# CIN tower on one core: a second pair of half-wide chunks at the end, and the last layer's weights cast later

## The chip, the cores and the metric

The kernel runs on one core of one Trainium2 chip. The metric is device time in microseconds (us) of one execution; of several executions the median counts. The engines of the core are PE (TensorE, matrix products), DVE (VectorE), ACT (ScalarE), POOL (GpSimd) and SP, which here only issues transfers. Each runs its own list of instructions in order and waits on semaphores that the others raise.

## The reference, cut to what matters

For each of 512 samples, 32 embedding rows of 16 numbers are looked up in 32 tables. A "compressed interaction network" of three layers follows, then a small dense network. All is in fp32.

```python
e = stack([tbl_0[ids[:, 0]], ..., tbl_31[ids[:, 31]]], axis=1)    # 512 x 32 x 16
x0 = h = e
for i in range(3):
    z = (x0[:, :, None, :] * h[:, None, :, :]).reshape(B, F * G, E)
    y = relu(einsum('oc,bce->boe', W[i], z) + b[i])                # 128 outputs
    x_keep, h = (y[:, :64], y[:, 64:]) if i < 2 else (y, y)
    xs.append(x_keep)
z = sum(concatenate(xs, axis=1), axis=2)                           # 512 x 256
h = relu(concatenate([z, dense_ctx], axis=1) @ W_top1 + b_top1)
h = relu(h @ W_top2 + b_top2)
return h @ W_top3
```

## The kernel before, in words

Columns are pairs (sample, embedding position). They are handled in **chunks**: 512 columns is a whole chunk (32 samples), 256 a half-wide one. `chunk_lookups` (L55) gives the list: two half-wide chunks, then 15 whole ones, so 17, numbered 0 to 16. Everything below exists once per chunk `c`.

Layer 0 has products of embedding pairs; PE multiplies them by `w0` in `layer0(c)` (L571, here **L0(c)**). Layers 1 and 2 have 2048 products per column, in eight **units** k = 0 to 7 of two 128-row tiles each; PE does them in `cross(layer, c)` (L623, here **cross(layer,c)**). DVE makes each unit with one elementwise product. By the table `KINDS = "PPDSSPSD"` three units (0, 1, 5) are plain fp32, which PE runs in two passes. The other five are split into a rounded high part and a remainder (high x high weights, high x low weights, low x high weights, each at one pass): ACT casts the high part (`z_high`, L710), and the low part is a subtraction, on POOL for kind S (`z_low`, L358; units 3, 4, 6) and on DVE for kind D (L478; units 2, 7). In layer 2 of the last chunk all five are POOL's. The weights of layers 1 and 2 are split the same way once: ACT casts `w_high` (`make_w_high`, L724, five pieces), DVE subtracts `w_low` (`make_w_low`, L506, five pieces).

PE's order is cross(1,0), L0(1), cross(2,0), cross(1,1), L0(2), cross(2,1), and so on: the next chunk's layer 0 stands between a chunk's layers 1 and 2. It fills the time in which ACT takes cross(1,c)'s result out of PSUM (`evacuate_h`, `evacuate_kept`, `turn_h`: seven or eight small ACT instructions) and DVE makes the first unit of layer 2 from it. After the last chunk's layer 1 there is no further chunk, and PE does there the first products of the dense network (`top_dense`, `top_first`, L643 and L649) for all samples but the last chunk's. Behind cross(2, last) come an evacuation, a sum on DVE, `top_last`, and the rest of the dense network.

PE waits before cross(2,0) until all pieces of `w_low` of layer 2 are there (L686). In ACT's list `make_w_high(2)` stands behind the high parts of cross(1,0) and ahead of `make_rest_high(1)`, the cast that L0(1)'s last product and POOL's `make_rest_low(1)` wait for, and ahead of the evacuations of cross(1,0) (L834 to 844). In DVE's list `make_w_low(2)` stands behind `make_layer0(1)` and ahead of layer 2 of chunk 0 (L550 to 558).

POOL's list (L392 to 416) is: the three lows of cross(1,c), the low of the rest rows of chunk c+1, some of the gathers of a later chunk (eight indirect transfers for a whole chunk, four for a half-wide one), the three lows of cross(2,c), again some gathers. Ahead of the last chunk it also makes two dense pieces (L363), and inside it `top1_low` (L375).

SP's list (L306 to 322) issues for each chunk: the store of gathered rows (`store_x0`), their rotated copies for layer 0 (`load_rot`), the repeated copies for layers 1 and 2 (`load_xrep`, eight transfers). At chunk 1 the two transfers of layer 2's weights (L314, L315) stand between `load_rot(1)` and `load_xrep(1)`.

## Time and profile before

| what | value |
|---|---|
| median of 3 runs | 500.84 us (500.59 to 501.01) |
| the profiled execution's own time | 501.61 us |
| its span in the trace | 499.8 us |
| PE busy | 481.5 us, 96% |
| DVE, ACT, POOL busy | 438.3, 383.8, 381.6 us |
| PE's share of the chain that ended last | 85% |
| PE's wait for the rest rows of chunk 1 | 4.2 us |

The profiled execution lies 0.77 us above the median, and 1.8 us of its time lie outside the span. The chain that ended last goes back from the last instruction to what released it, step by step; an engine with 85% of it is the one that the time is made of, and the other 15% are the places where it stood still or waited.

### The profile page before, as it was taken

The numbers are of one execution on the slowest core, as the hardware profiler recorded it, in microseconds if no ns is written. First come the engines' busy times: TensorE is split into PE (matmuls) and PEld (weight loads), VectorE is DVE, ScalarE is ACT, GpSimd is POOL, SyncE is SP. The second block draws the span as 40 slices with busy tenths as digits, with TensorE's granted clock in tenths as the row PEclk, the third lists the DMA queues.
The fourth block names the chain that finished last, engine by engine and source line by source line (L and its number), as shares of the span: only waits on it lengthen the run. The fifth ranks groups of instructions, "written<-read, shape, count | busy, mean of one in ns | idle before, by whom it ended". The sixth has DMA issues, their size and how long they took to land.

```text
span 499.8 us, 5385 instructions
## 1 busy us (share of the span) xinstructions
PE 481.5 (96%) x1669; PEld 306.5 (61%) x1669; DVE 438.3 (88%) x440; ACT 383.8 (77%) x549; POOL 381.6 (76%) x258
## 2 busy tenths in 40 slices
PE   5759999999999999999999999999999999999988
PEld 2448765666666665666566665656666666656762
DVE  2459899999999999999999999999999999999820
ACT  2459889888796969887896969788887969698632
POOL 6658697979879797979789797979798797648560
PEclk9997999999999999999999999999999999999998
DMA  4868591908365562909174663819082644702000
GB/s 143 224 172 233 128 232 44 245 20 210 79 178 118 149 149 80 218 14 267 19 195 102 169 129 120 178 42 251 16 232 57 191 106 141 155 1 84 1 0 0
DMA packets 25502, 63.59 MB, mean 127 GB/s; under 512 B 7105, under 2 KB 12641, under 8 KB 21634
## 3 DMA queue, kind: packets, MB, share of 16 engines
q1 hardware_dynamic: 21378, 62.20, 48.4%
q0 software_dynamic: 4096, 1.06, 1.8%
q8 instruction: 13, 0.21, 0.2%
q14 instruction: 15, 0.12, 0.1%
HBM read 61.66 MB, written 1.57 MB: 127 GB/s over the span
## 4 chain that ended last, share of the span: by engine, by line
PE 85%; POOL 7%; DMA 3%; ACT 2%; issue 1%; SPq 1%; POOLq 0%; DVE 0%; ACTq 0%
PE y L618 30%; PE y L608 14%; PE y L595 14%; PE y L597 14%; PE y L580 10%; POOL z_low L358 3%; POOL gathered L340 3%; DMA w_plain<-w 2%; PE h1a L695 1%; PE y L586 1%; SPq L304 1%; PE h1b L695 1%; DMA gathered<-table,idx 1%; POOLq L115 0%; ACT h1b L790 0%
## 5 line engine op out<-in xcount | busy, mean ns | idle before, releaser
L358 POOL TENSOR_TENSOR z_low<-z_whole,z_high 128x1024 fp32r<-128x1024 f32 (+1 forms) x104 | 233.5, 2280 | 57.0 <-ACT z_high L710 56.7
L618 PE MATMUL y<-z_plain,w_plain 128*128 128x512 f32 (+1 forms) x408 | 177.9, 572 | 1.8 <-ACT kept L707 1.6
L340 POOL DMA_INDIRECT gathered<-table,idx x128 | 121.5, 949 | 34.5 <-issue 32.7
L595 PE MATMUL y<-z_high,w_high 128*128 128x512 f32 (+1 forms) x340 | 141.7, 420 | 0.9 <-ACT z_high L710 0.9
L710 ACT ACTIVATE z_high<-z_whole 128x1024 fp32r<-128x1024 f32 (+1 forms) x104 | 103.0, 1007 | 37.6 <-DVE z_whole L451 35.8
L597 PE MATMUL y<-z_high,w_low 128*128 128x512 f32 (+1 forms) x340 | 128.3, 380 | 0.0
L618 PEld LDWEIGHTS y<-z_plain,w_plain 128*128 128x128 f32 x408 | 77.7, 192 | 69.4 <-issue 63.9
L608 PE MATMUL y<-z_low,w_high 128*128 128x512 f32 (+1 forms) x340 | 104.2, 418 | 1.5 <-POOL z_low L358 1.5
L608 PEld LDWEIGHTS y<-z_low,w_high 128*128 128x128 f32 x340 | 61.2, 188 | 28.2 <-issue 14.3
L595 PEld LDWEIGHTS y<-z_high,w_high 128*128 128x128 f32 x340 | 64.6, 190 | 21.2 <-ACT z_high L710 5.2
L478 DVE TENSOR_TENSOR z_low<-z_psum,z_high 128x1024 fp32r<-128x1024 f32 (+1 forms) x66 | 75.9, 1151 | 1.2 <-ACT z_high L710 1.2
L597 PEld LDWEIGHTS y<-z_high,w_low 128*128 128x128 f32 x340 | 64.5, 190 | 18.6 <-issue 7.2
L710 ACT ACTIVATE z_high<-z_psum 128x1024 fp32r<-128x1024 f32 (+1 forms) x66 | 64.2, 972 | 5.1 <-DVE z_psum L451 2.3
L580 PE MATMUL y<-z_plain,w_sb 128*128 128x512 f32 (+1 forms) x136 | 57.8, 567 | 1.4 <-DVE z_plain L439 1.4
L451 DVE TENSOR_TENSOR z_plain<-xrep,h1a 128x1024 f32<-128x1024 f32 (+1 forms) x34 | 37.8, 1154 | 17.8 <-ACT h1a L707 17.8
L707 ACT ACTIVATE h1a<-y,bias_sb 64x512 f32<-64x512 f32 (+1 forms) x34 | 21.3, 626 | 30.1 <-PE y L608 29.6
L451 DVE TENSOR_TENSOR z_whole<-xrep,h1b 128x1024 f32<-128x1024 f32 (+1 forms) x35 | 40.3, 1151 | 1.7 <-POOL z_low L358 1.7
L451 DVE TENSOR_TENSOR z_plain<-xrep,h0a 128x1024 f32<-128x1024 f32 (+1 forms) x34 | 38.9, 1148 | 2.5 <-DMA xrep<-x_rows 2.4
L580 PEld LDWEIGHTS y<-z_plain,w_sb 128*128 128x128 f32 x136 | 25.5, 189 | 25.3 <-issue 23.8
L790 ACT ACTIVATE h0b<-kept 32x512 f32<-32x512 f32 (+1 forms) x68 | 38.6, 568 | 1.7
L790 ACT ACTIVATE h1b<-h_flat 32x512 f32<-32x512 f32 (+1 forms) x68 | 38.5, 566 | 1.6
L451 DVE TENSOR_TENSOR z_whole<-xrep,h0b 128x1024 f32<-128x1024 f32 (+1 forms) x34 | 39.0, 1148 | 0.0
(88 smaller groups left out, 458.4 us busy)
## 6 DMA issues: line engine op xcount, KB each, us to landing
xrep<-x_rows SPq DMA_DIRECT2D x120, 256.0 KB, 7.7
rot<-x_rows SPq DMA_DIRECT2D x30, 512.0 KB, 5.7
rot<-x_rows SPq DMA_DIRECT2D x19, 256.0 KB, 2.9
gathered<-table,idx POOLq DMA_INDIRECT x128, 4.3
xrep<-x_rows SPq DMA_DIRECT2D x16, 128.0 KB, 5.5
rest_rot<-x_rows SPq DMA_DIRECT2D x15, 128.0 KB, 2.1
w_staging<-w SPq DMA_DIRECT2D x2, 640.0 KB, 5.0
xrep<-top SPq DMA_DIRECT2D x2, 512.0 KB, 4.2
```

Of the source, the lines that this page charges most:

```text
L340: nc.gpsimd.indirect_dma_start(out=gathered[:, u, q * EMB:(q + 1) * EMB], out_offset=None, in_=table, in_offset=bass.IndirectOffsetOnAxis( ...
L358: nc.gpsimd.tensor_tensor(out=z_low[:, no % SPLIT_RING, :, 0:n], in0=z_whole[:, whole_no[layer, c, k] % WHOLE_RING, :, 0:n], in1=z_high[:, ...
L451: return nc.vector.tensor_tensor(out=to, in0=rows_of(xrep[:, c % 2, :, :], at, UNIT, n).rearrange("p (t n) -> p t n", t=UNIT), in1=h[layer ...
L478: nc.vector.tensor_tensor(out=z_low[:, no % SPLIT_RING, :, 0:n], in0=z_psum[:, psum_no[layer, c, k] % PSUM_RING, :, 0:n], in1=z_high[:, no ...
L580: last = nc.tensor.matmul(acc[:, 0:n], w0_sb[:, UNIT * k + t, :], z_plain[:, no % PLAIN_RING, t, 0:n], start=k + t == 0, stop=False)
L595: nc.tensor.matmul(y_of(layer, c)[:, 0:n], w_high[layer][:, j, t, :], z_high[:, no % SPLIT_RING, t, 0:n], start=False, stop=False)
L597: nc.tensor.matmul(y_of(layer, c)[:, 0:n], w_low[layer][:, j, t, :], z_high[:, no % SPLIT_RING, t, 0:n], start=False, stop=False)
L608: last = nc.tensor.matmul(y_of(layer, c)[:, 0:cols[c]], w_high[layer][:, j, t, :], z_low[:, no % SPLIT_RING, t, 0:cols[c]], start=False, s ...
L618: last = nc.tensor.matmul(y_of(layer, c)[:, 0:cols[c]], w_plain[layer][:, j, t, :], z_plain[:, no % PLAIN_RING, t, 0:cols[c]], start=k + t ...
L707: return nc.scalar.activation(dst, src, ACT.Relu, bias=bias)
L710: return nc.scalar.activation(dst, src, ACT.Copy)
L790: nc.scalar.activation(h[layer][1][SPREAD * g:SPREAD * (g + 1), 0:n], flat[at:at + SPREAD, :], ACT.Copy).then_inc(h_ready[layer][1], 1)
```

## The change

Two edits. `chunk_lookups` now ends with two half-wide chunks too: 2 half-wide, 14 whole, 2 half-wide, so 18 chunks numbered 0 to 17; chunk 16 and chunk 17 share the samples of the old chunk 16. And the cast of layer 2's weights moves: on ACT behind the evacuations of cross(1,0), on DVE behind the first two units of layer 2 of chunk 0, and SP waits for these weights to land before it issues `load_xrep(1)`.

```diff
 def chunk_lookups(batch):
 
-    return 2 * [LOOKUPS // 2] + (batch // QUARTER // LOOKUPS - 1) * [LOOKUPS]
+    half = 2 * [LOOKUPS // 2]
+    return half + (batch // QUARTER // LOOKUPS - 2) * [LOOKUPS] + half
...
                     sp.dma_start(w_plain[2][:], w2[:, 0:PLAINS]).then_inc(w_loaded[2], 16)
+                    sp.wait_ge(w_loaded[2], 32)
                 load_xrep(c)
...
                     if k == 0 and layer == 1 and c:
                         make_last_low(2, c - 1)
+                    if k == 1 and layer == 2 and c == 0:
+                        make_w_low(2)
...
                     sum_kept2(c - 1)
-                else:
-                    make_w_low(2)
                 if c + 1 == chunks:
...
-                if c == 0:
-                    make_w_high(2)
                 if c + 1 < chunks:
                     make_rest_high(c + 1, (0, 1, 2))
...
                 turn_h(1, c)
+                if c == 0:
+                    make_w_high(2)
                 for j, k in enumerate(SPLIT_UNITS):
```

ACT's list around the evacuation of cross(1,0), before (`w2_high` are the cast weights, `rest_parts` the rest rows of chunk 1, `h1a`, `h1_flat`, `kept01`, `h1b` the evacuation):

```order
L710 ACTIVATE z_high<-z_psum 128x2x256
L710 ACTIVATE w2_high<-w_staging 128x256 x5
L710 ACTIVATE rest_parts<-rest_whole 32x256 x3
L707 ACTIVATE h1a<-y1,bias_sb 64x256 x2
L707 ACTIVATE h1_flat<-y1,bias_sb 64x256
L707 ACTIVATE kept01<-y1,bias_sb 64x256
L790 ACTIVATE h1b<-h1_flat 32x256 x4
L710 ACTIVATE z_high<-z_psum 128x2x256
```

and now:

```order
L712 ACTIVATE z_high<-z_psum 128x2x256
L712 ACTIVATE rest_parts<-rest_whole 32x256 x3
L709 ACTIVATE h1a<-y1,bias_sb 64x256 x2
L709 ACTIVATE h1_flat<-y1,bias_sb 64x256
L709 ACTIVATE kept01<-y1,bias_sb 64x256
L792 ACTIVATE h1b<-h1_flat 32x256 x4
L712 ACTIVATE w2_high<-w_staging 128x256 x5
L712 ACTIVATE z_high<-z_psum 128x2x256
```

The five casts of the weights moved past the casts of the rest rows and past the whole evacuation, and stand now directly ahead of the first high part of layer 2.

DVE's list at the start of layer 2 of chunk 0, before and now (`z_plain<-xrep,h1a` are units 0 and 1, `z_psum<-xrep,h1a` is unit 2):

```order
L439 TENSOR_TENSOR z_plain<-rot,h1b 128x2x256
L509 TENSOR_TENSOR w2_low<-w_staging,w2_high 128x256 x5
L451 TENSOR_TENSOR z_plain<-xrep,h1a 128x2x256 x2
L451 TENSOR_TENSOR z_psum<-xrep,h1a 128x2x256
L451 TENSOR_TENSOR z_whole<-xrep,h1a 128x2x256
```

```order
L441 TENSOR_TENSOR z_plain<-rot,h1b 128x2x256
L453 TENSOR_TENSOR z_plain<-xrep,h1a 128x2x256 x2
L513 TENSOR_TENSOR w2_low<-w_staging,w2_high 128x256 x5
L453 TENSOR_TENSOR z_psum<-xrep,h1a 128x2x256
L453 TENSOR_TENSOR z_whole<-xrep,h1a 128x2x256
```

Units 0 and 1 are now made ahead of the low parts of the weights, unit 2 and all behind it after them.

PE's list behind the last products of cross(1,16), before (layer 1 of the last, whole chunk) and now (layer 1 of the first of the two half-wide chunks):

```order
L608 MATMUL y1<-z_low,w1_high 128x512 x6
L646 MATMUL z_psum<-dense_parts,top1d_parts 128x512 x2
L646 MATMUL h0a<-dense_parts,top1d_parts 128x512
L646 MATMUL h0b<-dense_parts,top1d_parts 128x512
L658 MATMUL z_psum<-sums_high,top1_high 128x480 x2
```

```order
L610 MATMUL y1<-z_low,w1_high 128x256 x6
L582 MATMUL y0<-z_plain,w0_sb 128x256 x4
L588 MATMUL y0<-rest_parts,w_rest_parts 128x256
L620 MATMUL y1<-z_plain,w2_plain 128x256 x4
L597 MATMUL y1<-z_high,w2_high 128x256
```

Where the dense network's first products stood, there is now a half-wide L0(17) and then cross(2,16); the dense products follow one chunk later, behind cross(1,17), with 496 columns in place of 480.

## Rows read from the trace of the kernel before

**Rows 1.** The timeline, PE, chunks 0 and 1: start us, busy us, instruction, [idle before]

```profile
30.06 1.89 PE L580 MATMUL y<-z_plain,w_sb 128*128 128x256 f32 x8
...
38.05 3.75 PE L618 MATMUL y<-z_plain,w_plain 128*128 128x256 f32 x8 [1.56 <-ACT kept L707]
...
53.29 0.74 PE L608 MATMUL y<-z_low,w_high 128*128 128x256 f32 x4 [0.64 <-POOL z_low L358]
```

**Rows 2.** The timeline, ACT: weights' cast, then the evacuation of the half-wide cross(1,1)

```profile
33.16 1.64 ACT L710 ACTIVATE w_high<-w_staging 128x256 fp32r<-128x256 f32 x5 [5.22 <-DMA w_plain<-w]
...
54.07 0.90 ACT L707 ACTIVATE h1a<-y,bias_sb 64x256 f32<-64x256 f32 x2 [2.10 <-PE y L608]
...
55.39 0.47 ACT L707 ACTIVATE kept<-y,bias_sb 64x256 f32<-64x256 f32 x1
55.88 1.58 ACT L790 ACTIVATE h1b<-h_flat 32x256 f32<-32x256 f32 x4
57.49 0.60 ACT L710 ACTIVATE z_high<-z_psum 128x512 fp32r<-128x512 f32 x1
```

**Rows 3.** The timeline, POOL, chunks 0 and 1

```profile
25.66 3.77 POOL L358 TENSOR_TENSOR z_low<-z_whole,z_high 128x512 fp32r<-128x512 f32 x3
35.19 0.77 POOL L348 TENSOR_TENSOR rest_parts<-rest_whole,rest_parts 32x256 fp32r<-32x256 f32 x1 [5.76 <-ACT rest_parts L710]
...
44.73 0.95 POOL L340 DMA_INDIRECT gathered<-table,idx  x1 [0.16 <-issue]
...
49.46 3.78 POOL L358 TENSOR_TENSOR z_low<-z_whole,z_high 128x512 fp32r<-128x512 f32 x3
```

**Rows 4.** The timeline, PE, last two chunks

```profile
437.25 3.59 PE L580 MATMUL y<-z_plain,w_sb 128*128 128x512 f32 x8
...
440.91 3.60 PE L618 MATMUL y<-z_plain,w_plain 128*128 128x512 f32 x8
...
452.96 3.60 PE L618 MATMUL y<-z_plain,w_plain 128*128 128x512 f32 x8
...
471.12 3.60 PE L618 MATMUL y<-z_plain,w_plain 128*128 128x512 f32 x8
...
483.39 0.72 PE L608 MATMUL y<-z_low,w_high 128*128 128x512 f32 x2 [0.53 <-POOL z_low L358]
483.96 0.53 PE L664 MATMUL z_psum<-sums,xrep 128*128 128x32 f32 x4
```

**Rows 5.** The timeline, DVE: low parts of the weights, then first units of cross(2,1)

```profile
33.61 1.77 DVE L509 TENSOR_TENSOR w_low<-w_staging,w_high 128x256 fp32r<-128x256 f32 x5 [4.20 <-ACT w_high L710]
...
55.01 1.28 DVE L451 TENSOR_TENSOR z_plain<-xrep,h1a 128x512 f32<-128x512 f32 x2 [1.49 <-ACT h1a L707]
56.21 0.69 DVE L451 TENSOR_TENSOR z_psum<-xrep,h1a 128x512 f32<-128x512 f32 x1
```

**Rows 6.** Busy time by stretch: us, PE, PEld, DVE, ACT, POOL (instructions), granted clock, DMA share, GB/s

```profile
38.00:43.30 5.30, 5.25 (x16) 4.56 (x17) 5.12 (x9) 5.10 (x12) 4.67 (x5) 0.50 0.71 235
```

**Rows 7.** The tile w_plain: the issue of layer 2's plain weights, transfers' landing

```profile
L315 SPq DMA_DIRECT2D w_plain<-w x1: 432/432/432, 22.7 to 22.7; - x1
...
DMA to landing us min/median/max: 4.9/7.7/10.5
```

**Rows 8.** The timeline, SP's issues: load_xrep(1), store_x0(2), load_rot(2)

```profile
23.16 5.23 SPq L304 DMA_DIRECT2D xrep<-x_rows  x8
33.70 0.34 SPq L266 DMA_DIRECT2D x_rows<-gathered  x1
...
36.90 1.25 SPq L285 DMA_DIRECT2D rot<-x_rows  x2
```

**Rows 9.** The page's list of transfers: KB each, median us from issue to landing

```profile
rot<-x_rows SPq DMA_DIRECT2D x30, 512.0 KB, 5.7
```

**Rows 10.** The timeline, ACT, evacuation of the whole chunk's cross(1,15)

```profile
439.40 0.68 ACT L707 ACTIVATE kept<-y,bias_sb 64x512 f32<-64x512 f32 x1
```

**Rows 11.** The timeline, POOL, lows of cross(2,15)

```profile
444.75 7.13 POOL L358 TENSOR_TENSOR z_low<-z_whole,z_high 128x1024 fp32r<-128x1024 f32 x3 [8.17 <-ACT z_high L710]
```

## The prediction

> **What bounds the kernel now.** I read the page first: PE is busy 96% of the span, and the chain that ended last lies on PE. So only places where PE stands still can give time, and only new standstills can take it. The timeline of PE shows two such places near the two edits. At the start PE ends L0(1)'s products at about 31.9 (30.06 + 1.89) and starts cross(2,0) at 38.05 [rows 1]. The reason is in the row of the weights' cast: ACT sat 5.22 us, until 33.16, for the transfer of layer 2's weights [rows 2], with the rest rows' cast and the evacuation of cross(1,0) queued behind. POOL, which waits for the rest rows, sat 5.76 us [rows 3]. At the end there is little: cross(2,16) ran from 471.12 to 483.96, 12.84 us, where cross(2,15) took 12.05 (440.91 to 452.96); 0.53 of it is a wait for POOL's last low part [rows 4].
>
> **The start, step by step.** In the new order nothing stands ahead of ACT's evacuation of cross(1,0), which can begin when PE passes on, about 30.25 [rows 1]. The half-wide evacuation lasts 3.42 us up to the next high part (54.07 to 57.49) [rows 2], so ACT reaches the weights at 33.7, when they have long landed if SP's wait is short (a rival, below). The casts take 1.64 [rows 2]; DVE trails by 0.45 and takes 1.77 [rows 5], so the last low part is there at 35.9. PE starts cross(2,0) at 35.95, 2.1 earlier than 38.05.
>
> What ends last is not this, though. PE needs 6.03 us per half-wide cross (half of 12.05 [rows 4]), so it could finish cross(1,1) at 48.0; POOL cannot follow. Its list has the lows of cross(2,0), four gathers, and the lows of cross(1,1). In the old trace these last ran from 49.46 to 53.24, and PE waited 0.64 for them at 53.29 [rows 1, 3]. New: DVE makes unit 2 by 36.55, ACT's cast of 0.60 [rows 2] gives the first high part at 37.2 and the next, POOL's first, at 37.8. POOL's third needs unit 6: behind two casts more come ACT's evacuation of L0(1) (0.90 and 0.47 with little overlap, 1.3 [rows 2]) and then its cast, so 40.4. POOL ends it at 41.65 (a third of 3.77 [rows 3]), and the gathers take 4.73 to the next low (44.73 to 49.46 [rows 3]): the lows of cross(1,1) start at 46.55 instead of 49.46. **The start gives 2.9 us.** The rest of cross(1,1) and all that follows is carried forward by that much, since PE then runs without a gap.
>
> The old trace shows no case of PE starting at 35.95, so I bound this. Below: PE's own restart alone, 2.1 us. Above: 3.4, if one of POOL's handovers is shorter; more is excluded by POOL's order. I take 2.9, since POOL's rows name its steps. The granted clock is the doubt: from 38.0 to 43.3 it was 0.50, the 1.2 GHz level, after PE had done next to nothing from 31.9 to 38.05 [rows 1, 6]. In the new order PE pauses from about 32.0 to 35.95, 4 us instead of 6. If it comes back at 1.2 GHz and stays there up to 43.3 as before, it loses half of 7.35, and cross(1,1) ends at 51.7 instead of about 50.9: 0.8 less gain.
>
> The Trainium skill speaks against the start ("TensorE: Matmul & The Clock Gate", section "What's actually happening"): the throttled clock is the default and only activity lifts it. By that rule a pause that is merely shorter still ends at the low clock; the sum would then be 501.2 instead of 500.4. No row here shows a pause of 4 us.
>
> **The end, step by step.** PE's columns are the same in sum. Half-wide products cost PE no more per column: eight passes of 256 columns took 1.89, of 512 columns 3.59 [rows 1, 4]. The costs are what PE waits for.
> - cross(2,15), still whole, now has only a half-wide L0(16) ahead of it, 1.83 instead of 3.66 us (437.25 to 440.91 [rows 4]). PE could start 1.83 earlier, but the evacuation ends at 440.08 [rows 10], and POOL's lows still run from 444.75 to 451.88 [rows 11], because they hang on ACT, not on PE. Behind them come four products of 0.23 (12.05 less six plain units' tiles at 0.86, over 30 products): end at 452.8 instead of 452.96. Gain 0.15; 1.7 of the 1.83 is lost.
> - The other half of layer 0, L0(17), is now done later: +1.83.
> - cross(2,16), half-wide, with only 1.83 us of L0(17) as cover: counted from ACT's first evacuation, the kept part ends after 1.79 (54.07 to 55.86) and the first high part is there after 4.02 (58.09) [rows 2]. PE comes to that one after 1.85 + 1.72 = 3.6 and waits 0.45; for the next two, each a cast of about 0.6 apart while PE needs 0.46, another 0.25; unit 6 comes behind the evacuation of L0(17), after 7.1, and PE waits 0.3. With 0.2 for the start: +1.2.
> - cross(1,17): ACT has the evacuation of cross(2,16) and the two casts of the dense weights between its high parts, in half the time: +0.5 by the same counting. POOL's two dense pieces fit in front of its lows there, and would be late next.
> - The dense network's 24 products get 16 columns more: 24 x 0.23 x 16/512 = +0.17.
> - Behind the last cross: POOL's five half-wide lows need 1.26 each and are done before PE, so the 0.8 by which cross(2,16) outlasted cross(2,15) goes: -0.8. The evacuation and the sum on DVE behind it are half-wide; the 64-row evacuation took 0.47 against 0.68 [rows 2, 10], so -0.2 each, an estimate: -0.4.
>
> Sum: -0.15 + 1.83 + 1.2 + 0.5 + 0.17 - 0.8 - 0.4 = **+2.4 us**. The two waits of the halves are bounded by 0 (ACT, DVE and POOL keep up) and 3.0 (each half loses 1.5), so the end costs 0.8 to 3.8.
>
> A rule weighed here: DVE makes ten half-wide products per layer. Two took 1.20 from start to start [rows 5], so ten take 6.0, just PE's 6.03. The Trainium skill ("VectorE: DVE Perf Modes", section "The DRAIN you can't avoid") says the next instruction does not start until the pipe is empty; at 0.69 each, ten would take 6.9 and each of the half-wide crosses lose up to 0.9 more, for some 503 in sum. The row shows the shorter step, so I keep 500.4.
>
> **Sum.** -2.9 + 2.4 = -0.5. The profiled execution took 501.61, so 501.1 under the same profile; it lies 0.77 above the median of 500.84, so I forecast **500.4 us** for the median, the odd 0.05 being rounding. A measurement of this kernel tells 0.2%, 1.0 us, from no change: this is no change.
>
> **The rivals.**
> - *The halves keep PE's pace.* For it: DVE's ten steps fit. Against: ACT's row of 4.02 to the first high part. Then the waits of 1.2 and 0.5 go: 498.7, faster. Chance 0.2.
> - *SP's new wait becomes the bound* (slower). It holds `load_xrep(1)`, `store_x0(2)` and `load_rot(2)`. The plain weights landed 10.5 us after their issue at 22.7, with `load_xrep(1)` beside them; the same tile took 4.9 at best [rows 7]. Landing again at 33.2, SP issues `load_xrep(1)` until 38.4 (5.23) and the store and rotated rows until 42.9 (4.45, from 33.70 to 38.15) [rows 8]; these land 5.7 later [rows 9], at 48.6, and ACT copies from them ahead of the high parts of cross(1,1), which I count on at 42.6. ACT has 1.7 us in hand there before POOL waits, so 4.3 are lost at POOL: the start costs 1.4 instead of giving 2.9, 504.7 us. It decides from a landing later than about 29. Against it: without the eight transfers beside them, the weights should be near the lower figure. Chance 0.1.
> - *The low clock returns* to 43.3: 501.2. The pause is shorter by a third, which speaks against it, and POOL hides most of it. Chance 0.1.
>
> **How the numbers follow.** My forecast has 0.6, and by itself 499.4 to 501.4. Faster by over 0.2%: 0.18 of the first rival and 0.12 of mine, 0.3. Slower: 0.1 of SP's wait, 0.03 of the clock and 0.03 of mine, 0.16. Same: the remaining 0.54. The range reaches from the first rival's 498.7, a little below, to the upper bound of the end's cost (2.4 becomes 3.8, 501.8) with some of the clock: 498.6 to 502.2; SP's case is left out.
>
> **What would show it.** Right: ACT's wait for `w_plain` gone, cross(2,0) starting near 36 and L0(2) near 51.0 instead of 53.9; at the end cross(2,15) taking over 12.5 us, and waits of PE for `z_high` in cross(2,16) of about 1 us in sum. Wrong: L0(2) starting later than 52 (then clock or SP, to be told by the granted clock and SP's issue of `load_xrep(1)`), or a cross(2,16) of 6.1 us.

## The result, and the profile after

The change takes 502.68 us (median of 18 runs, 500.27 to 505.98) and the kernel before 500.84 (18 runs, 499.41 to 502.22): ratio 1.0044, 95% interval 1.0026 to 1.0063. It is slower by about 2 us, where 500.4 and no change were forecast. The profiled execution took 503.57 us with a span of 501.8, against 501.61 and 499.8 before.

**The start.** The timeline of PE in the kernel after (columns as before: start, busy us, engine, line, operation; lines of the engines' code are 2 higher), from L0(1) to L0(2):

```profile
30.49 1.89 PE L582 MATMUL y<-z_plain,w_sb 128*128 128x256 f32 x8
...
36.42 3.75 PE L620 MATMUL y<-z_plain,w_plain 128*128 128x256 f32 x8 [3.92 <-DVE w_low L513]
...
51.62 3.60 PE L582 MATMUL y<-z_plain,w_sb 128*128 128x512 f32 x8
```

and L0(2) in the kernel before (five of its eight products, the view ends at 56):

```profile
53.87 2.31 PE L580 MATMUL y<-z_plain,w_sb 128*128 128x512 f32 x5
```

PE comes to cross(2,0) at 36.42 instead of 38.05 [rows 1] and to L0(2) at 51.62 instead of 53.87. L0(1) itself began 0.43 later in this execution, so that the distance from L0(1) to L0(2) shrank from 23.81 to 21.13. ACT and POOL in the same place:

```profile
34.11 1.64 ACT L712 ACTIVATE w_high<-w_staging 128x256 fp32r<-128x256 f32 x5
```

```profile
38.26 3.82 POOL L360 TENSOR_TENSOR z_low<-z_whole,z_high 128x512 fp32r<-128x512 f32 x3 [2.85 <-ACT z_high L712]
...
46.95 3.79 POOL L360 TENSOR_TENSOR z_low<-z_whole,z_high 128x512 fp32r<-128x512 f32 x3
```

ACT no longer waits for `w_plain`, and the lows of cross(1,1) begin at 46.95 instead of 49.46 [rows 2, 3]. From cross(2,0) to L0(2) PE waits for nothing. The granted clock fell as before, though the pause was shorter: it was 0.50 from about 35.5 to 42.3. The stretch in the view by stretches (us, PE, PEld, DVE, ACT, POOL with instructions, granted clock, DMA share, GB/s):

```profile
36.00:42.20 6.20, 5.78 (x19) 5.09 (x20) 6.06 (x11) 5.09 (x11) 3.80 (x3) 0.50 0.56 150
```

SP's wait for the weights ended with the landing at 30.8. SP's issues (load_xrep(1), then the first transfer of load_rot(2)), and its row in the list of waits (total us, times, longest):

```profile
30.80 3.58 SPq L305 DMA_DIRECT2D xrep<-x_rows  x8
...
38.40 0.32 SPq L281 DMA_DIRECT2D rest_rot<-x_rows  x1
```

```profile
SPq L305 <- DMA w_plain<-w: 7.5, 1, 7.5
```

**After the start**, 1.1 us of the gain is given back between L0(2) and L0(3): these are 23.52 apart instead of 22.43 (76.30 before, 75.14 after). The chain of waits, cut to this stretch (start, us, what), and ACT's row at its end:

```profile
45.99 9.42 DMA gathered<-table,idx
...
55.81 2.48 DMA x_rows<-gathered
...
59.24 5.10 DMA rot<-x_rows
```

```profile
64.36 0.60 ACT L749 ACTIVATE h1b<-rot 128x512 f32<-128x512 f32 x1 [1.20 <-DMA rot<-x_rows]
```

The last gather of chunk 3 landed 9.42 us after it began (8.44 before), and the store behind it 2.0 us after SP had issued it (1.3 before), so the rotated rows of chunk 3 came when ACT had already waited 1.20 for them. From L0(3) on the distance to the kernel before stays between 1.2 and 1.35 us up to L0(16), which starts at 435.90 instead of 437.25 [rows 4].

**The end.** PE's timeline from L0(16) on: the starts of L0(16), cross(2,15), cross(1,16), L0(17), cross(2,16) and a wait in it, cross(1,17) and a wait in it, cross(2,17), and the last chain:

```profile
435.90 1.89 PE L582 MATMUL y<-z_plain,w_sb 128*128 128x256 f32 x8
...
438.83 3.67 PE L620 MATMUL y<-z_plain,w_plain 128*128 128x512 f32 x8 [0.93 <-ACT kept L709]
...
451.63 1.89 PE L620 MATMUL y<-z_plain,w_plain 128*128 128x256 f32 x8
...
457.81 1.89 PE L582 MATMUL y<-z_plain,w_sb 128*128 128x256 f32 x8
...
459.89 1.97 PE L620 MATMUL y<-z_plain,w_plain 128*128 128x256 f32 x8
...
462.08 0.38 PE L597 MATMUL y<-z_high,w_high 128*128 128x256 f32 x1 [0.22 <-ACT z_high L712]
...
467.23 1.89 PE L620 MATMUL y<-z_plain,w_plain 128*128 128x256 f32 x8
...
471.93 0.39 PE L597 MATMUL y<-z_high,w_high 128*128 128x256 f32 x1 [0.28 <-ACT z_high L712]
...
480.23 1.89 PE L620 MATMUL y<-z_plain,w_plain 128*128 128x256 f32 x8
...
486.40 0.52 PE L666 MATMUL z_psum<-sums,xrep 128*128 128x16 f32 x4
...
488.81 5.40 PE L697 MATMUL h1a<-z_plain,xrep 128*128 128x512 f32 x8 [0.17 <-ACT z_plain L709]
```

From L0(16) to the first product of the last chain it is 50.50 us instead of 46.71 (437.25 to 483.96 [rows 4]): +3.8. The last chain is about 0.5 shorter, so the end costs 3.3. The sum of the two profiles: -2.25 at L0(2), +0.9 by L0(16), +3.35 behind it, which is the 2.0 between the spans. These are two single executions, each 0.8 to 0.9 above its kernel's median.

### The profile page after: what moved, and what is told of

It reads as the page before. It is cut to its first block, busy times and chain, and to the rows that moved or that the text cites. A ratio compares the mean times of both kernels' runs of the same rounds, so it can differ in the third digit from the quotient of the medians.

```text
span 501.8 us, 5679 instructions
## 1 busy us (share of the span) xinstructions
PE 485.1 (97%) x1762; PEld 315.9 (63%) x1762; DVE 441.1 (88%) x465; ACT 389.2 (78%) x580; POOL 380.8 (76%) x265
## 4 chain that ended last, share of the span: by engine, by line
PE 82%; DMA 6%; POOL 4%; ACT 2%; issue 2%; DVE 2%; SPq 0%; ACTq 0%
PE y L620 29%; PE y L610 14%; PE y L597 13%; PE y L599 13%; PE y L582 9%; POOL gathered L342 3%; DMA gathered<-table,idx 2%; POOL z_low L360 2%; PE h1a L697 1%; DMA xrep<-top 1%; DMA rot<-x_rows 1%; DMA x_rows<-gathered 1%; ACT z_high L712 1%; PE h1b L697 1%; PE y L588 1%
## 5 line engine op out<-in xcount | busy, mean ns | idle before, releaser
L597 PE MATMUL y<-z_high,w_high 128*128 128x512 f32 (+1 forms) x360 | 144.0, 406 | 1.8 <-ACT z_high L712 1.6
L599 PE MATMUL y<-z_high,w_low 128*128 128x512 f32 (+1 forms) x360 | 130.8, 369 | 0.0
L620 PEld LDWEIGHTS y<-z_plain,w_plain 128*128 128x128 f32 x432 | 81.6, 192 | 70.6 <-issue 64.1
L597 PEld LDWEIGHTS y<-z_high,w_high 128*128 128x128 f32 x360 | 68.6, 190 | 23.6 <-ACT z_high L712 8.9
L480 DVE TENSOR_TENSOR z_low<-z_psum,z_high 128x1024 fp32r<-128x1024 f32 (+1 forms) x70 | 77.7, 1109 | 4.3 <-ACT z_high L712 4.1
L610 PEld LDWEIGHTS y<-z_low,w_high 128*128 128x128 f32 x360 | 63.4, 189 | 25.2 <-issue 13.4
L599 PEld LDWEIGHTS y<-z_high,w_low 128*128 128x128 f32 x360 | 68.6, 191 | 16.8 <-issue 6.2
L712 ACT ACTIVATE z_high<-z_psum 128x1024 fp32r<-128x1024 f32 (+1 forms) x70 | 65.7, 939 | 5.7 <-DVE z_psum L453 2.9
L582 PEld LDWEIGHTS y<-z_plain,w_sb 128*128 128x128 f32 x144 | 27.0, 189 | 23.2 <-issue 21.4
```

The lines of the kernel that those rows point to most:

```text
L480: nc.vector.tensor_tensor(out=z_low[:, no % SPLIT_RING, :, 0:n], in0=z_psum[:, psum_no[layer, c, k] % PSUM_RING, :, 0:n], in1=z_high[:, no ...
L582: last = nc.tensor.matmul(acc[:, 0:n], w0_sb[:, UNIT * k + t, :], z_plain[:, no % PLAIN_RING, t, 0:n], start=k + t == 0, stop=False)
L597: nc.tensor.matmul(y_of(layer, c)[:, 0:n], w_high[layer][:, j, t, :], z_high[:, no % SPLIT_RING, t, 0:n], start=False, stop=False)
L599: nc.tensor.matmul(y_of(layer, c)[:, 0:n], w_low[layer][:, j, t, :], z_high[:, no % SPLIT_RING, t, 0:n], start=False, stop=False)
L610: last = nc.tensor.matmul(y_of(layer, c)[:, 0:cols[c]], w_high[layer][:, j, t, :], z_low[:, no % SPLIT_RING, t, 0:cols[c]], start=False, s ...
L620: last = nc.tensor.matmul(y_of(layer, c)[:, 0:cols[c]], w_plain[layer][:, j, t, :], z_plain[:, no % PLAIN_RING, t, 0:cols[c]], start=k + t ...
```

## The experiments

Every run is given by its median and its ratio to the kernel before, run on the same chip beside it, with the 95% interval. A ratio of 0.001 is 0.5 us.

| run | what | median us | ratio |
|---|---|---|---|
| e1_halves | the halves alone | 502.76 | 1.0038 (1.0009 to 1.0067) |
| e2_weights | the weights' move alone, with SP's wait | 499.86 | 0.9974 (0.9948 to 1.0000) |
| e3_weights_no_sp_wait | the move without SP's wait | 498.91 | 0.9957 (0.9937 to 0.9977) |
| e4_weights_warm | e2 with idle products in PE's pause | 502.0 | 1.0006 (0.9971 to 1.0042) |
| e5_gathers | e3, gathers of chunk 3 six and two | 497.41 | 0.9933 (0.9911 to 0.9955) |
| e6_both_no_sp_wait | the whole change without SP's wait | 502.01 | 1.0029 (1.0011 to 1.0047) |
| e7_last_chain_busy | before, idle products in the last chain | 498.95 | 0.9969 (0.9956 to 0.9983) |
| e8_sp_wait_alone | before, with SP's wait alone | 499.01 | 0.9971 (0.9952 to 0.9989) |
| e9_weights_gathers_busy | e12 with idle products at the start | 496.05 | 0.9924 (0.9896 to 0.9952) |
| e10_halves_last_busy | e1 with idle products in the last chain | 501.98 | 1.0029 (1.0001 to 1.0056) |
| e11_six_two | last whole chunk divided six and two | 507.13 | 1.0111 (1.0066 to 1.0156) |
| e12_weights_gathers_last_busy | e5 with idle products in the last chain | 497.14 | 0.9927 (0.9903 to 0.9951) |
| e13_both_gathers_last_busy | e12 with the halves | 500.81 | 1.0028 (1.0001 to 1.0055) |
| e14_dense_later | e12, dense loads three chunks later | 496.64 | 0.9924 (0.9902 to 0.9946) |

### The two edits apart: e1, e2, e3

e1 has the first hunk of the diff alone, e2 the others, e3 the others without SP's line:

```
-                    sp.wait_ge(w_loaded[2], 32)
```

e1 expected: 

> The half-wide last chunks alone. Theory A (the trace of the change read part by part: the end costs about 3.8 us of waits and layer 0's second half, less 0.5 behind the last product): 3.3 us slower, about 504.1 us, with the waits of cross(2,15) to cross(2,17) as in the change's trace. Rival B (the end costs what was forecast or less, and the weights' move is what loses): at most 2.4 us slower, 503.2 or less. Under both the start is that of the kernel before: L0(2) near 53.9.

e2 expected: 

> The weights' move alone, SP's wait included, whole last chunk. Theory A: 1.2 us faster (L0(2) 2.3 earlier than 53.9, of which 1.1 is given back at L0(3), where ACT waits for the rotated rows of chunk 3): about 499.6 us, and a wait of ACT for rot of about 1 us near 64. Rival B: as slow as the kernel before or slower.

e3 expected: 

> The weights' move without SP's new wait. If that wait is what makes the rotated rows late (it holds store_x0(2) and load_rot(2) behind it), the wait of ACT for rot near 64 goes, and it is about 1 us faster than the kernel with the wait. If those rows are late because the gathers of chunk 3 are issued late and land slowly, nothing changes: within 0.3 us of the kernel with the wait. The weights may land near 33.1 as before, which is still ahead of ACT's cast at 34.1.

The move gains, as A has it, so that B falls there; but the halves alone, at 502.76, lie on B's side of A's 504.1. They cost 1.9 us in these runs, and the move gives 1.3 with SP's wait and 2.2 without it. Neither e2's profile nor e3's has the wait for `rot` near 64 that A counted on, and e2 has SP's wait: that this wait makes the rows of chunk 3 late is not borne out.

The profile of e1 shows why a start must not be priced from one execution. Nothing at its start was changed, yet ACT got the weights at 31.63 and L0(2) began at 52.37, 1.5 before the kernel before:

```profile
31.63 1.64 ACT L711 ACTIVATE w_high<-w_staging 128x256 fp32r<-128x256 f32 x5 [3.46 <-DMA w_plain<-w]
```

```profile
52.37 3.60 PE L581 MATMUL y<-z_plain,w_sb 128*128 128x512 f32 x8
```

Over the six executions with the casts in their old place, the start of the casts and of L0(2) move together; with the casts moved, the weights have landed before ACT comes to them, and L0(2) no longer hangs on the landing:

| | casts of the weights | L0(2) | apart | L0(1) to L0(2) |
|---|---|---|---|---|
| before | 33.16 | 53.87 | 20.71 | 23.81 |
| e1 | 31.63 | 52.37 | 20.74 | 22.27 |
| e7 | 34.10 | 54.84 | 20.74 | 24.65 |
| e10 | 31.14 | 51.88 | 20.74 | 21.79 |
| e11 | 33.13 | 53.85 | 20.72 | 23.70 |
| e8 (SP's wait) | 31.33 | 52.06 | 20.73 | 21.83 |
| after, e2, e3, e4, e6 | 33.77 to 34.31 | 51.04 to 51.62 | | 20.88 to 21.27 |

The five of the old order without SP's wait have 23.24 on average from L0(1) to L0(2), the moved ones 21.0: the move is worth 2.2 on average there, and 2.8 only against an execution such as the one the prediction was read from. The plain weights themselves landed 8.0 to 11.3 us after their issue in the twelve executions without SP's wait, and 6.0 to 7.9 in the four with it.

### What the wait of SP does by itself: e8, e6

e8 adds SP's wait to the kernel before and moves nothing; e6 takes it out of the whole change.

```
                     sp.dma_start(w_plain[2][:], w2[:, 0:PLAINS]).then_inc(w_loaded[2], 16)
+                    sp.wait_ge(w_loaded[2], 32)
```

e8 expected: 

> The kernel before with SP's wait for the weights alone, and no cast moved. Theory A (the start's gain was read from an execution in which the weights landed late, at 33.16 us; ACT's wait for them is shorter in others): with the transfers held back the weights land near 30.8, ACT's wait shrinks to some 2.9 us, L0(2) starts near 51.9 and the time is about 500.0. If the place of the casts is all that counts: 501.0. If the held transfers cost more than the earlier landing gives: 501.5 or more.

e6 expected: 

> Both edits of the change, without SP's wait for the weights. If that wait costs the 0.95 us by which the weights' move with it (499.86) was slower than without it (498.91), the time is 501.7 instead of 502.7. If the difference was chance, or is hidden behind something else in the whole change, it is 502.5 to 502.9.

e8 is 0.9971, as good as the move with the wait (0.9974): with the transfers of `load_xrep(1)` held back the casts begin at 31.33, and L0(2) at 52.06, near the 51.9 of theory A. Its time, 499.01, is 1.0 below A's 500.0.

```profile
31.33 1.64 ACT L711 ACTIVATE w_high<-w_staging 128x256 fp32r<-128x256 f32 x5 [2.67 <-DMA w_plain<-w]
```

So the two parts of the second edit are substitutes: by the ratios either gives about as much as both together. (By the profile alone this would not be seen: e10, with neither, has 21.79 from L0(1) to L0(2), e8 has 21.83.) Once the casts are moved, the wait only delays what is behind it on SP. e3 is 0.0017 under e2 and e6 0.0015 under the change, 0.8 us each, but each pair is within its intervals, and e6's 502.01 lies between its two expectations. The profiles of e2 and e3 show no such cost: from L0(1) to the last chain e2 took 450.87 us and e3 451.13, and what e2 lost to e3 it lost in the last chain (17.2 us against 15.8), where its clock fell earlier. That SP's wait costs 0.8 is therefore not shown.

### The clock at the start: e4

Four idle products of PE, in the pause ahead of cross(2,0); DVE waits for them before it writes their bank again.

```
+                    for _ in range(4):
+                        last = nc.tensor.matmul(z_psum[:, 0, 0, :], w0b_sb[:, 0, :], ...)
+                    last.then_inc(warm_done, 1)
```

e4 expected: 

> The weights' move with four idle products on PE in the pause before cross(2,0), into a buffer that is free there, so that the granted clock has no reason to fall. Theory A (POOL's lows of cross(1,1) and then the rotated rows of chunk 3 set the pace, the clock is hidden): granted clock 1.0 throughout, L0(2) at most 0.5 us earlier than without the idle products, total within 0.5 us of it. Rival C (the low clock is what costs, and makes the runs of the change spread from 500.3 to 506.0): 1.5 to 2.5 us faster than without them, and runs closer together.

In its profile the clock stays at the higher level, and the plain products of cross(2,0) take 1.97 us instead of the change's 3.75. The same two rows of e4, then of e3:

```profile
36.63 1.97 PE L622 MATMUL y<-z_plain,w_plain 128*128 128x256 f32 x8 [0.49 <-issue]
...
51.59 3.60 PE L584 MATMUL y<-z_plain,w_sb 128*128 128x512 f32 x8
```

```profile
36.60 2.93 PE L618 MATMUL y<-z_plain,w_plain 128*128 128x256 f32 x8 [3.93 <-DVE w_low L511]
...
51.56 3.60 PE L580 MATMUL y<-z_plain,w_sb 128*128 128x512 f32 x8
```

L0(2) still begins at 51.59, against 51.56 in e3. There, and in e2, the clock was low for some 3.4 us (37.5 to 40.9 in e3), PE afterwards waited 0.67 to 0.73 for POOL's lows, and POOL set the end of the start: so short a low stretch costs nothing. The change and e6 are another case. Their clock was low for some 6.8 us, and PE waited for nothing up to L0(2). Where PE waits for POOL, L0(2) follows POOL's last low by 0.63 (49.46 + 3.78 and 53.87 before [rows 3]); by that POOL would have let it start at 51.37 in the change and at 51.04 in e6, and it started at 51.62 and 51.42. There the low clock costs 0.25 and 0.4.

Six of e4's twelve runs took 498.1 to 500.7 and six 503.3 to 506.4. The first six are those with a granted clock of 0.997 or 1.0 over the whole execution, the other six those with 0.990 or 0.993. Only a run of the first group has a profile, so where in the execution the clock was low is open, and the median says nothing on the start.

### Moving POOL's gathers: e5, e12, e9

e5 is e3 with six instead of four gathers of chunk 3 in POOL's pause ahead of the lows of cross(2,0):

```
-                    for q in range(lookups[3] // 2):
+                    for q in range(lookups[3] - 2):
```

e5 expected: 

> The weights' move without SP's wait (498.91 us in its own run), and six instead of four of chunk 3's gathers ahead of POOL's lows of cross(2,0), two behind. Theory A: with the weights moved, POOL sets the end of the start (PE waits 0.67 us for the lows of cross(1,1)) and has 2.84 us of idle time ahead of the lows of cross(2,0) that the two gathers (2.5 us) fit into; the lows of cross(1,1) start some 2 us earlier, PE's wait of 0.67 goes, and the time is about 498.2. Rival R (the late rotated rows of chunk 3 take back a good part of the gain in most runs): these rows come 2.5 us earlier as well, so up to 1.1 more is gained, about 497.2, with a narrower spread. Rival P (PE at the low clock is the bound itself): no change, 498.9.

e5 is 0.9933, under e3's 0.9957, with intervals that overlap. Its profile has L0(1) and L0(2) 20.99 apart, no shorter than e3's 20.90: rival P holds for the start of that execution, PE itself at the low clock is now the bound (the clock was at 0.50 from 35.0 to 41.8, and PE waited for nothing). Its span is 2.2 under e3's all the same; 1.6 of that is the last chain, in which its clock did not fall (below). So its median, near rival R's number, isn't R's proof.

e12 adds three idle products to the last chain, e9 also twelve short ones to PE's pause at the start:

```
+                    pe.wait_ge(h_ready[1][0], 2)
+                    pe.wait_ge(kept_ready[1], 1)
+                    for _ in range(12):
+                        nc.tensor.matmul(y_of(2, 0)[:], w_high[1][:, 0, 0, :], ...)
```

e12 expected: 

> The weights' move without SP's wait, chunk 3's gathers six and two (497.41 us with these), and the three idle products in the last chain. Theory A: another 0.5 to 1.3, according to how many executions had the low clock there: 496.1 to 496.9. Rival (the six runs at 497.41 were low by chance): 497.5 or more.

e9 expected: 

> As the run before, and twelve idle products of 0.23 us (2.8 in sum) on PE between the end of L0(1) and the arrival of layer 2's weights, where PE waits 3.9 us. Theory A (with the gathers moved, PE at the low clock is what sets the end of the start, since its two crosses took 15.06 us there instead of 12.3): the clock stays up, L0(2) starts 1.5 to 2 us earlier than 51.30, time 494.5 to 495. Theory B (POOL still sets it, low clock or not, as it does with the gathers four and four): L0(2) near 51 and 496.5. Rival: the products run at the low clock themselves and hold PE up, 497.5 or more.

```profile
36.45 1.97 PE L618 MATMUL y<-z_plain,w_plain 128*128 128x256 f32 x8 [0.82 <-issue]
...
50.50 3.59 PE L580 MATMUL y<-z_plain,w_sb 128*128 128x512 f32 x8
```

With POOL out of the way a long low stretch counts: L0(1) and L0(2) are 19.99 apart in e9, where the clock stayed up, and 21.02 in e12, where it was low from 35.3 to 42.1. That is 1.0 us, less than the 1.5 to 2 of theory A, since PE in e9 waits 0.62 for a high part of ACT. A short one doesn't count here either: e14 (below) has e12's start, without idle products, and met the low clock from 37.4 to 40.8 only; there they are 19.93 apart. But in e9's profile the rows of chunk 3 came late again, ACT waited for them, and L0(3) lost 1.86 of it:

```profile
64.00 0.60 ACT L756 ACTIVATE h1b<-rot 128x512 f32<-128x512 f32 x1 [1.97 <-DMA rot<-x_rows]
```

e12's 497.14 lies between its theories, and e9's 496.05 nearer to B's 496.5 than to A's 495; by the ratios e9 (0.9924) and e12 (0.9927) are the same. e9 has the lowest median of all, 496.05, 4.4 us under the kernel before beside it.

### The late rows of chunk 3: e14

The dense network's six loads, which SP issues just ahead of chunk 3's store, are issued three chunks later (and cast accordingly): `c == 2` becomes `c == 5` on SP and ACT.

e14 expected: 

> The weights' move without SP's wait, chunk 3's gathers six and two and the idle products in the last chain, with the six loads of the dense network, which SP issues between chunk 2's transfers and the store of chunk 3, three chunks later. Theory A (the late rows of chunk 3 that cost PE 0.7 to 1.5 us in some executions are late because the store of the gathered rows lands late behind other transfers of that stretch): the store of chunk 3 lands 2.5 us after its issue instead of 4.4, ACT does not wait for rot near 64, and the time falls by up to 1 us, 496.2, ratio 0.990 to 0.992. Rival (the dense loads are small and the lateness is of the transfers of xrep and rot themselves): no change, ratio 0.9927 within 0.002.

The issue of the store's second part and that of the first transfer that waits for the store, in e9 and in e14:

```profile
53.32 0.49 SPq L267 DMA_DIRECT2D x_rows<-gathered  x1
58.30 0.32 SPq L280 DMA_DIRECT2D rest_rot<-x_rows  x1
```

```profile
53.11 0.49 SPq L267 DMA_DIRECT2D x_rows<-gathered  x1
54.99 0.32 SPq L280 DMA_DIRECT2D rest_rot<-x_rows  x1
```

The store landed 1.4 us after SP had issued it in e14 and 4.5 in e9, and ACT did not wait for `rot`. But e5 has 1.45, with the dense loads where they were, and e13 2.0; only e9 and e12 (4.4) are late. L0(2) began at 50.20 in e14, by the short low stretch, so that its profile differs from e12's in more than the store. The ratio, 0.9924, is that of e12, so the median doesn't tell the theories apart; the runs lie closer together (495.91 to 497.15, e12's 496.08 to 499.12). That the dense loads cause the lateness is not shown. What is: the wait near 64 (1.2 to 2.0 us) came in 3 of 10 executions with the casts moved (the change, e12, e9) and in none of 6 with the casts in their old place, where L0(2) came at 51.88 or later (51.62, 51.61 and 50.50 in the three). What makes those rows late is open.

### What the halves cost: e7, e10, e13, e11

In the last chain of the kernel before the granted clock falls as well. PE's row and the view by stretches, before:

```profile
486.86 5.40 PE L695 MATMUL h1a<-z_plain,xrep 128*128 128x512 f32 x8 [0.17 <-ACT z_plain L707]
```

```profile
487.00:490.50 3.50, 3.50 (x5) 1.44 (x6) 0.00 (x0) 1.54 (x3) 0.00 (x0) 0.51 0.00 0
```

The eight h1a products took 5.40 us there and in the change, but 3.70 in the profiles of e1 and e6. e7 keeps PE busy ahead of them, in the kernel before:

```
             top_last(part, 0, kept01_summed)
+            for _ in range(3):
+                nc.tensor.matmul(h[1][0][:], w_high[2][:, 0, 0, :], ..., start=True, stop=True)
             top_last(part, 1, kept2_summed)
```

e7 expected: 

> The kernel before, with three idle products of 512 columns (0.23 us each) where PE waits 0.69 us for the last sum, so that it is not idle there. Theory A (the granted clock of 0.50 in the last chain, in which eight h1a products take 5.40 us instead of 3.70, comes of the narrow products and pauses ahead of it, and makes up 1.7 us of the kernel before and of the whole change alike, though not of every execution): h1a takes 3.7 in the profile and the time is 499.2 to 500. Rival: the clock falls all the same, 501.0, or the products only stand in the way, 501.2.

e10 does the same to the halves alone, e13 to both edits (e12 with the halves):

e10 expected: 

> The halves alone (502.76 us in their own run, 1.8 over before), with three idle products in the last chain, as in the run that had them alone (498.95, 1.3 under before). Theory A (the halves cost 3.3 us on PE's path, and the runs of the halves alone hid part of that because the last chain met the low clock less often): with the clock up in both, this is 3.3 slower than the idle products alone, 0.4 of the three products being on the path here since PE waits only 0.22 there: 502.3 to 502.7, ratio 1.004 to 1.005. Theory B (the halves cost the 1.8 that their median shows): 500.8 to 501.2, ratio 1.001 to 1.002.

e13 expected: 

> The kernel of the weights' move without SP's wait, chunk 3's gathers six and two and three idle products in the last chain (ratio 0.9927), with the last whole chunk divided into halves as well. Theory A (the halves cost 3.3 us on PE's path wherever the start stands, and the two edits of the change add up): 3.3 to 3.7 over the kernel without halves, ratio 0.999 to 1.001. Theory B (the halves cost the 1.8 of their own run, and the change lost its start's gain somewhere else, in the two edits together): ratio 0.996 or less if only the 1.8 is added, 1.003 or more if the start's gain is lost beside halves.

e7 is 0.9969, and h1a takes 3.70 (theory A):

```profile
485.61 0.94 PE L692 MATMUL h1a<-w_high 128*128 128x512 f32 x3
...
487.71 3.70 PE L698 MATMUL h1a<-z_plain,xrep 128*128 128x512 f32 x8 [0.17 <-ACT z_plain L710]
```

Its time, 498.95, is just under A's 499.2. In all six executions with these idle products h1a took 3.70. The ten others differ. With the last chunk whole, five had 5.25 to 6.20 (before, e2, e3, e4, e8) and one 3.70 (e5); with a divided one, two had 3.70 (e1, e6) and two 5.40 (the change, e11). So the halves' shorter pause in the last chain (0.22 us for the last sum instead of 0.69) may save the 1.7 in some executions, which would be why their cost looks small in e1's median. That is an argument from few executions.

With the clock up in both, e10 against e7 is 0.0060, 3.0 us. The other pairs that differ by the halves: the change against e2, 0.0070 (3.5); e6 against e3, 0.0072 (3.6); e13 against e12, 0.0101 by the ratios, 3.7 by the medians; the halves alone, 1.9. Each pair is uncertain by some 1.7 us; together they lie on theory A's 3.3 and not on B's 1.8, though e10, at 501.98, came out between the two, and e13, at 1.0028, above A's 0.999 to 1.001 and just under B's 1.003, with an interval that holds both (one of its twelve runs took 505.53; the two medians alone give 1.0013). The traces settle it. From L0(16) to the last chain's first product it is 50.35 to 50.62 in all five executions with the halves (the change, e1, e6, e10, e13), and 46.69 to 46.78 in all ten with the last chunk whole: 3.6 to 3.9 more, of which the last chain, 0.4 shorter at the same clock (15.40 against 15.84), gives a little back. In e13, where no rows of chunk 3 came late, nothing is lost between the start and the end: 383.29 us from L0(2) to L0(16), 383.38 before.

e11 divides the last whole chunk six and two:

```
-    half = 2 * [LOOKUPS // 2]
-    return half + (batch // QUARTER // LOOKUPS - 2) * [LOOKUPS] + half
+    return 2 * [LOOKUPS // 2] + (batch // QUARTER // LOOKUPS - 2) * [LOOKUPS] + [LOOKUPS - 2, 2]
```

e11 expected: 

> The last whole chunk divided into six lookups and two instead of four and four, the weights as in the kernel before. Theory A (what the halves lose first is the cover of a whole L0 for ACT's evacuation ahead of cross(2,15), and after that handovers of ACT that are too long for a half-wide cross): L0(16) lasts some 2.75 us, PE's wait of 0.93 for the kept rows goes, cross(2,16) is three quarters wide with fewer waits, but the two crosses of the last chunk, 128 columns wide, are bound by the fixed part of ACT's and DVE's instructions, some 4 us each instead of 3: 502 to 503, no better than the halves. Rival: cost follows the width of the last piece alone (a short last chain): 500 to 501.

It took 507.13, worse than either theory. The cover theory holds in its place (PE doesn't wait for the kept rows ahead of cross(2,15), but waits 1.39 ahead of cross(2,16), behind the narrow L0(17)). What was missed is the price of narrow products. PE in cross(1,17), 128 columns wide:

```profile
475.87 0.27 PE L598 MATMUL y<-z_high,w_low 128*128 128x128 f32 x1
475.98 0.27 PE L596 MATMUL y<-z_high,w_high 128*128 128x128 f32 x1
476.09 0.28 PE L598 MATMUL y<-z_high,w_low 128*128 128x128 f32 x1
```

These follow each other by 0.11 us. In the change, at 256 columns, it is 0.12, and before, at 512, 0.23. So a quarter of the width takes half of the time, and cross(2,17) took 4.64 us in e11 instead of the 3.0 of its columns. The Trainium skill ("TensorE: Matmul & The Clock Gate", section "LDWEIGHTS (loading the stationary operand)") says that a weight load's time goes with its columns, 1.2 of them to a nanosecond; 128 of them are 107 ns by that, an estimate. The 0.11 agrees. In the rows of these loads each lasts 0.19, and they too start 0.11 apart, so that they overlap. That the loads set the pace below 256 columns is argued from this; no run changes the loads alone.

## Why the prediction was wrong, by its steps

It forecast -0.5 and got about +2. The mechanism was right, the start gains and the end costs; the terms that failed were sizes. The start's -2.9 was worth 2.2 on average by the traces and in e3, and 1.3 in e2. The end's +2.4 measured +3.3. With e2's 1.3 that makes +2.0, all that was measured. With 2.2 it makes +1.1, and the change's own execution lost another 1.1 where the prediction has "all that follows is carried forward by that much"; how often that happened in the runs behind the median is not known.

**The start's 2.9 was right for the execution it was read from, and too much for the kernel.** By its steps: casts at 34.11 (33.7 forecast), the first POOL low at 38.26 (37.8), the lows of cross(1,1) at 46.95 (46.55), PE at cross(2,0) at 36.42 (35.95), L0(2) at 51.62 (51.0), all late by 0.4 to 0.6, of which 0.43 is L0(1)'s own start; what L0(2) lost beside this is PE at the low clock (below). But the 5.22 us that ACT waits for the weights [rows 2] is a landing, and it differs between executions: the casts began between 31.14 and 34.10 in five of them. The prediction subtracted 0.77 for the profile's distance to the median, and did not ask which of its terms that 0.77 belonged to. Against the average of the five the move is worth 2.2.

**"All that follows is carried forward by that much" failed in three executions of ten with the casts moved, the change's own among them.** What was late next was not an engine but the rows of chunk 3, whose gathers, store and rotated loads run beside the rest. In the change's profile this took 1.1 of the gain, in e12 1.3 and in e9 1.9; in the seven others L0(2) and L0(3) are 22.4 to 22.5 apart, as before, and nothing was lost.

**SP's wait** was expected to be harmless up to a landing near 29 and to lose 4.3 if it came at 33.2. It landed at 30.8, ACT waited 0.94 for `rot` near 44, and POOL did not notice. The argument against that rival, that the weights alone would land near the lower figure of [rows 7], did not hold: they took 7.9 us from their issue. The 4.9 belongs to another transfer, layer 1's weights at 4.5 us (L260), which the view counts under the same name. Whether the wait costs anything in the whole change is not shown (e2, e3, e6).

**The low clock** came back, as the third rival had it: 0.50 up to 42.3. It was priced at 0.8 and cost 0.25 in the change's execution, because "POOL hides most of it", as the rival says; with POOL's gathers moved (e9, e12) as long a low stretch costs 1.0. The Trainium skill ("TensorE: Matmul & The Clock Gate", section "What's actually happening"), which the prediction weighed, has the throttled clock as the default that only activity lifts. The trace agrees so far: in the pause of 3.92 us the clock fell. In e3, after a pause of 3.93, it fell at 37.5, when PE was at work again.

**The end** was forecast at +2.4 and measured +3.3, inside the bounds of 0.8 to 3.8. The mechanism holds: PE waits for ACT's kept rows (0.93) ahead of cross(2,15), and for high parts in cross(2,16) and cross(1,17). The difference in steps: L0(16) with cross(2,15) 15.73 instead of 15.55 (+0.18); L0(17) with cross(2,16) 9.42 instead of 9.06 (+0.36); cross(1,17) 6.71 instead of 6.53 (+0.18); and cross(1,16) and cross(2,17) 6.18 and 6.17 instead of 6.03 (+0.29 for both). So most of the difference is in "Half-wide products cost PE no more per column": a half-wide cross without a wait takes 6.18 from start to start (cross(1,16)), and half of a whole one is 6.03, some 0.15 us more in each of the four, 0.6 in sum. The row that the prediction quoted gave a sign of it: eight passes of 256 columns took 1.89 and of 512 columns 3.59 [rows 1, 4], 53% and not half, though a part of that is the end of the last product. By the prediction's own terms the bounds are 0.7 and 3.7, not 0.8 and 3.8 (2.35, less 1.7 or plus 1.3).

**The rule on DVE** that would have cost 0.9 per half-wide cross did not come true. Two of the half-wide units at the start of cross(2,0), after:

```profile
36.24 0.69 DVE L453 TENSOR_TENSOR z_psum<-xrep,h1a 128x512 f32<-128x512 f32 x1
36.84 0.68 DVE L453 TENSOR_TENSOR z_whole<-xrep,h1a 128x512 f32<-128x512 f32 x1
```

They start 0.60 apart and last 0.69: the next begins before the last has ended. The section of the Trainium skill that the prediction cites ("VectorE: DVE Perf Modes", section "The DRAIN you can't avoid") adds that a next instruction which is not held starts earlier. The prediction left that out; the rows agree with it.

## What to carry to other kernels

A wait for a transfer is a sample: before pricing its removal, see what the same wait is in other executions, and subtract the profile's distance to the median from the term that varies, not from the sum. A stretch that is pulled forward takes the slack from the transfers that fed the next one, so the gain has to be followed through the next chunk's loads, not only its engines. Dividing a tile costs at every border (a cover that is halved, evacuations and casts that don't halve) and in products whose pace no longer shrinks with their columns (0.23 us at 512, 0.12 at 256, 0.11 at 128).

## What was not expected of the hardware

After a chain of narrow products (32 columns before, 16 in the change) with short pauses, 2.9 and 2.4 us long, the granted clock fell to 0.50 (the 1.2 GHz level) just when eight full products followed: 5.40 us instead of 3.70. With three idle products of 512 columns in the pause for the last sum (0.69 us, 0.22 with the halves) it stayed up in six executions of six; without them it fell in seven of ten. They took some 1.5 us off the kernel before (0.9969). Whether the wide products or the filled pause did it is not separated. At another place, the start, the same level cost nothing when it lasted some 3.4 us and 0.25 to 0.4 when it lasted 6.8, because POOL set the end there or nearly did.
